# Two PSUM tiles per operation when the third layer splits its products into high and low parts

### Which function is being tuned?

```python
def _L2_gnn_ref(x, W, adj, bias):
    adj_0 = jnp.diag(jnp.diagonal(adj))
    adj_1 = jnp.triu(adj, k=1)
    adj_2 = jnp.tril(adj, k=-1)
    h = jnp.einsum('bjf,kfo->kbjo', x, W)
    out = jnp.einsum('ij,bjo->bio', adj_0, h[0]) + jnp.einsum('ij,bjo->bio', adj_1, h[1]) + jnp.einsum('ij,bjo->bio', adj_2, h[2])
    return out + bias[None, None, :]
...
x = _layernorm(x + _L2_gnn_ref(x, L2_gnn_W, adj, L2_gnn_bias), axis=-1)
```

### What was edited?

One ScalarE operation now rounds the high parts of two neighbouring tiles, and one VectorE operation subtracts both; each covers 2 tiles x 2 kinds x 128 columns. The first waits for both tiles' matmuls, the second for both tiles' scaling operations. The scaling stays one operation for each tile. TensorE's waits are as before, and the semaphores of both parts are now raised by two at a time.

```diff
+        def h_banks(t):
+
+            return psS[t % 4 // 2][:].rearrange("p (u x) -> p u x", u=2)[:, :, C:3 * C].rearrange(
+                "p u (k c) -> p u k c", k=2)
+
+        def h_part(t, k0, cs):
+
+            return H[:, k0:k0 + 2, t:t + 2, cs].rearrange("p k u c -> p u k c")
...
             def h_hi_diag(b, ts):
                 for t in ts:
                     cs = slice(b % 4 * C, b % 4 * C + C)
-                    act.wait_ge(h_ps, b * NT + t + 1)
-                    nc.scalar.copy(H[:, 0:2, t, cs],
-                                   h_bank(t)[:, C:3 * C].rearrange("p (k c) -> p k c", k=2)).then_inc(h_hi, 1)
+                    if t % 2 == 0:
+                        act.wait_ge(h_ps, b * NT + t + 2)
+                        nc.scalar.copy(h_part(t, 0, cs), h_banks(t)).then_inc(h_hi, 2)
                     nc.scalar.activation(slot(b)[:, t * P:(t + 1) * P], h_bank(t)[:, 0:C], ACT.Copy,
                                          scale=dcol[:, t:t + 1]).then_inc(h_r, 1)
...
             def h_low(b, ts):
-                for t in ts:
+                for t in ts[::2]:
                     cs = slice(b % 4 * C, b % 4 * C + C)
-                    dve.wait_ge(h_hi, b * NT + t + 1)
-                    dve.wait_ge(h_r, b * NT + t + 1)
-                    nc.vector.tensor_tensor(H[:, 2:4, t, cs],
-                                            h_bank(t)[:, C:3 * C].rearrange("p (k c) -> p k c", k=2),
-                                            H[:, 0:2, t, cs].bitcast(F32), ALU.subtract).then_inc(h_lo, 1)
+                    dve.wait_ge(h_hi, b * NT + t + 2)
+                    dve.wait_ge(h_r, b * NT + t + 2)
+                    nc.vector.tensor_tensor(h_part(t, 2, cs), h_banks(t), h_part(t, 0, cs).bitcast(F32),
+                                            ALU.subtract).then_inc(h_lo, 2)
```

### What does the profiler show before the change?

How to read it: one execution, slowest core, us unless ns; L and a number is a source line. 1 busy time by engine, 2 the same in 40 slices (tenths; PEclk the granted TensorE clock), 3 DMA queues, 4 the chain that set the end, 5 groups by cost and what they waited for, 6 DMA issues and landing times.

```text
span 804.1 us, 13201 instructions
## 1 busy us (share of the span) xinstructions
PE 757.0 (94%) x3654; PEld 564.3 (70%) x3654; DVE 612.0 (76%) x1585; ACT 565.5 (70%) x1229; POOL 242.7 (30%) x299
## 2 busy tenths in 40 slices
PE   7899999999999999999998889999599999999985
PEld 4676666666666658888446567667488888888874
DVE  2767786878778866777787978644897998999994
ACT  5968696877878675665845942741399898989883
POOL 0100000000000010000204732482356777868651
PEclk7999999999999999999998999999899999999998
DMA  8530110101000000000000000010000110110001
GB/s 297 213 103 7 47 53 0 52 0 52 3 23 26 1 0 1 0 0 1 1 1 0 1 1 1 27 52 2 1 23 17 54 41 18 48 42 24 14 28 39
DMA packets 22974, 26.44 MB, mean 33 GB/s; under 512 B 1168, under 2 KB 18832, under 8 KB 22928
## 3 DMA queue, kind: packets, MB, share of 16 engines
q1 hardware_dynamic: 22928, 25.90, 9.4%
HBM read 17.50 MB, written 4.19 MB: 27 GB/s over the span
## 4 chain that ended last, share of the span: by engine, by line
PE 33%; DVE 12%; ACT 8%; issue 7%; POOL 1%; DVEq 0%; ACTq 0%; POOLq 0%
PE psS L1123 7%; PE psO L689 6%; PE psS L1208 5%; PE psS L1154 3%; PE psT L625 3%; DVE arena L811 2%; ACT H L1316 2%; PE psS L651 1%; DVE arena L804 1%; ACT arena L712 1%; ACT arena L1318 1%; PE psB L609 1%; PE psT L1133 1%; DVE bnst L1493 1%; ACT arena L770 1%
## 5 line engine op out<-in xcount | busy, mean ns | idle before, releaser
L689 PE MATMUL psO<-arena 128*128 128x256 f32 x496 | 119.1, 383 | 6.3 <-ACT arena L738 4.6
L343 PE MATMUL psO<-arena 128*128 128x512 f32 x256 | 120.2, 593 | 0.0
L456 ACT COPY arena<-psT 128x512 f32<-128x512 f32 x128 | 68.8, 591 | 54.8 <-PE psT L327 54.7
L689 PEld LDWEIGHTS psO<-arena 128*128 128x128 f32 x496 | 89.8, 190 | 22.5 <-issue 8.7
L712 ACT ACTIVATE arena<-arena,negmax 128x1024 f32<-128x1024 f32 x64 | 75.1, 1174 | 31.4 <-DVE negmax L811 31.4
L984 POOL TENSOR_SCALAR negmax<-rowmax 128x1 f32<-128x1 f32 x64 | 12.8, 201 | 271.4 <-DVE rowmax L536 271.4
L530 DVE SCALAR_TENSOR_TENSOR arena<-psS,G 128x1024 f32<-128x1024 f32 x64 | 77.8, 1216 | 19.0 <-PE psS L294 15.2
L811 DVE CUSTOM_DVE_ANT_0 arena<-arena,G 128x1024 f32<-128x1024 f32 x64 | 89.0, 1391 | 0.0
L536 DVE CUSTOM_DVE_ANT_0 arena<-psS,arena 128x1024 f32<-128x1024 f32 x64 | 78.4, 1225 | 11.2 <-DVE arena L530 8.6
L461 ACT ACTIVATE arena<-arena,negmax 128x1024 f32<-128x1024 f32 x64 | 74.5, 1164 | 1.7 <-POOL negmax L984 1.7
L625 PE MATMUL psT<-ident,arena 128*128 128x128 f32 x512 | 67.4, 275 | 8.1 <-ACT arena L770 6.6
(11 more groups left out here) (190 smaller groups left out, 1506.7 us busy)
## 6 DMA issues: line engine op xcount, KB each, us to landing
arena<-xt_dram SPq DMA_DIRECT2D x8, 512.0 KB, 4.4
X<-adj_dram SPq DMA_DIRECT2D x4, 1024.0 KB, 10.2
X<-adjt_dram SPq DMA_DIRECT2D x4, 1024.0 KB, 8.1
X<-x_dram SPq DMA_DIRECT2D x8, 512.0 KB, 3.8
arena<-X SPq DMA_DIRECT2D x8, 512.0 KB, 2.9
out_dram<-arena SPq DMA_DIRECT2D x16, 256.0 KB, 2.3
wl2S<-wl_dram SPq DMA_DIRECT2D x1, 192.0 KB, 9.2
w1tS<-w1t_dram SPq DMA_DIRECT2D x1, 128.0 KB, 10.9
```

The costliest lines, as they stand in the source:

```text
L343: mm = nc.tensor.matmul(psO[:], hN[:, q, m, 0:C], PT[:, hq, m, :], start=(m == 0), stop=(m == NT - 1))
L689: mm = nc.tensor.matmul(o, hN[:, q, m, 0:C], PT[:, pair // 2, m, pair % 2 * 2 * P:(pair % 2 + 1) * 2 * P], start=(m == 0), stop=(m == NT - 1))
```

### How long did it take before?

| what | us |
|---|---|
| median of three runs | 805.61 |
| the profiled execution's own time | 805.84 |
| its span in the profile | 804.1 |
| PE busy in the span | 757.0 |
| DVE busy | 612.0 |
| ACT busy | 565.5 |
| POOL busy | 242.7 |

### What was predicted before the run?

The prediction took TensorE to set the pace in batches 4 to 7, with late PSUM banks now stopping it; 6 + 0.8 + 1.6, about 8.4 us, gave 814.0 us, range 809.5 to 817.5.

### What happened to the run time?

Run time went up by 1.8%.

The changed kernel takes 818.92 us (median of four runs, 818.48 to 819.67) against 804.73 us for the kernel before (four runs, 803.82 to 805.93). The ratio is 1.0177, with a 95% interval of 1.0163 to 1.0191: 14.2 us slower. The profiled execution of the changed kernel took 819.67 us, with a span of 817.9 us.

A forecast was written before the change was run, and what follows sets the result against it.

The forecast's parts named there:

- What bounds batches 4 to 7: Batches 4 to 7: TensorE sets the pace, its 32 tiles taking 21.3 us; cheaper ScalarE and VectorE operations buy nothing.
- The main cause: Batches 4 to 7: a pair's first bank returns too late, about 1.05 us more than TensorE needs for four tiles.
- The loop: From a pair's matmuls through high part, scalings and low part back to TensorE: 2.2 us before, 3.7 us after the change.
- The size in batches 4 to 7: Batches 4 to 7: up to seven late bank returns, 5 to 7.5 us, plus about 0.8 us for the last pair.
- the returns: Batches 4 to 7: up to seven late returns of banks to TensorE, 5 to 7.5 us, entered in the sum as 6.
- the last pair: End of batches 4 to 7: the last pair of tiles adds about 0.8 us ahead of the agg.
- its own 1.05: Batches 4 to 7: about 1.05 us by which the 3.7 us loop exceeds TensorE's need for four tiles.
- In batches 0 to 3 the other work of VectorE hides part of the loop: Batches 0 to 3: the delay is partly hidden, leaving 0.3 to 0.7 us per batch, 1 to 3 us in all.

### Why was the prediction too low?

The forecast was 814.0 us, 8.4 us above the kernel before; measured were 818.92 us, 14.2 above it.

**What bounds batches 4 to 7: right.** The prediction read that TensorE sets the pace there, with ScalarE and VectorE only keeping up. With eight PSUM banks in place of four in that stage, and all merged operations kept, TensorE ran without a pause and the stage took 22.8 us, as before the change, instead of 30.6; the whole kernel took 810.11 us.

**The main cause: right.** The kernel is slower because PSUM banks come back to TensorE too late: two tiles' banks are now handed on together. The first tile's bank now waits for the second tile's matmul, for the high parts of both, for a second scaling and for the low parts of both, while TensorE has only one other pair of banks to fill. The loop was forecast at 3.7 us for four tiles and measured 3.70. It is the waiting, and not the merging, that costs: with the waits of pairs but no operation merged the kernel took 819.23 us, the changed one 818.92, the one before 804.73. That rules out the wide operations, which took 0.58 us on ScalarE and 0.69 on VectorE.

**The size in batches 4 to 7: nearly right.** The forecast was 6 us for the returns and 0.8 for the last pair, together 6.8; measured 7.8. There were seven returns, the most that had been thought possible. The first cost 0.9 us and the other six 1.12 each, 3.70 less the 2.58 us in which TensorE does four tiles when nothing stops it; the prediction had taken 2.66 for these, from busy time, and put 6 us on the returns, less than seven times its own 1.05. That leaves 0.2 us for the last pair, which was mis-sized the other way.

**The step that failed: "In batches 0 to 3 the other work of VectorE hides part of the loop; I put 0.3 to 0.7 us on each batch."** It was put into the sum as 1.6 us and measured 4.9, 1.2 us for each batch in the mean. VectorE's other work hid the loop only where it had been late already. TensorE in batches 1 and 2 of the kernel before:

```profile
441.94 2.82 PE L1190 MATMUL psS<-wl2S,arena 128*128 128x384 f32 x8
445.45 2.82 PE L1190 MATMUL psS<-wl2S,arena 128*128 128x384 f32 x8 [0.69 <-DVE H L1479]
...
451.02 5.56 PE L1190 MATMUL psS<-wl2S,arena 128*128 128x384 f32 x16
```

In batch 1 the second four tiles already started 3.51 us after the first, as VectorE was late (in batch 3, 3.21 us); in batches 0 and 2 nothing stopped TensorE. In the changed kernel they start 3.70 to 3.74 us after the first in all four batches. So batches 1 and 3 grew by 0.7 and 1.0 us, and batches 0 and 2 by 1.7 and 1.5. In batch 2 of the kernel before it was 6.13 us from the first matmul to the norm that ScalarE does behind the eighth tile:

```profile
451.02:457.15 6.13, 6.13 (x25) 3.73 (x24) 5.44 (x29) 5.74 (x19) 3.88 (x3) 1.00 0.00 0
```

In the changed kernel a batch has two parts in that place, one for each four tiles (here batch 1; the first two numbers are the stretch and its length, then PE's busy time):

```profile
444.01:447.72 3.71, 2.83 (x10) 1.45 (x9) 2.83 (x17) 2.49 (x7) 3.71 (x3) 1.00 0.00 0
447.72:451.62 3.90, 3.90 (x20) 2.76 (x20) 3.15 (x11) 2.82 (x10) 0.15 (x1) 1.00 0.01 2
```

That is 7.61 us. The first part is the full loop of 3.7 us, as in batches 4 to 7, for VectorE had its statistics done and stood waiting for the pair:

```profile
446.88 0.69 DVE L1488 TENSOR_TENSOR H<-psS,H 128x512 fp32r<-128x512 f32 x1 [0.59 <-ACT arena L1327]
```

The second part ends in the chain that leads to the next batch: the last high parts, now 512 columns after the last matmul, and two scalings stand ahead of ScalarE's norms, 0.99 us where it was 0.53 for the last tile alone (450.63 to 451.62 us in the changed kernel, 456.62 to 457.15 before); the norms stand ahead of the transposes, and these ahead of the next matmuls. So the whole period of a batch grew from 8.5 us (the mean of three, 433.76 to 459.34) to 9.8, where the forecast, with 0.4 us on each batch, had counted on more than half of the loop's 1.05 us of delay being covered. With the low part done one tile at a time again, TensorE started the second four tiles of a batch 3.15 us after the first (441.76 to 444.91) instead of 3.71. The period of a batch was then 9.25 us, the four batches took 36.0 us instead of 38.1, and the kernel 813.08 us: they follow the return of the bank.

**Not in the prediction: the clock.** In the profiled execution of the changed kernel TensorE's granted clock fell behind the gap ahead of the first agg, and the first block of it took 5.95 us instead of 4.35. Busy us of the five engines, then the clock:

```profile
470.00:472.00 2.00, 0.14 (x1) 0.00 (x0) 1.74 (x5) 1.82 (x7) 0.58 (x1) 1.00 0.01 4
472.00:474.00 2.00, 1.73 (x4) 1.49 (x5) 0.17 (x1) 0.87 (x3) 2.00 (x2) 0.55 0.03 8
474.00:476.00 2.00, 2.00 (x7) 1.55 (x7) 0.00 (x0) 0.00 (x0) 0.96 (x1) 0.59 0.00 0
476.00:478.00 2.00, 2.00 (x10) 1.61 (x9) 0.00 (x0) 0.00 (x0) 0.00 (x0) 1.00 0.00 0
```

It is no part of the main cause. The kernel with the waits of pairs alone kept its clock in this place and was as slow.

**The sum.** The two stages give 4.9 + 7.8 = 12.7 us of the 14.2 between the medians. The last 1.5 us isn't assigned. The clock was worth 1.6 us in the profiled execution, but probably little in the median: its mean was 0.981 in that execution (819.67 us) and 0.989 in the other three (818.48 to 818.95). Seven more runs of the kernel before spread over 2.5 us (803.39 to 805.92), and against their median, 805.74, the changed kernel is 13.2 us slower. Of the 14.2 us the forecast had 8.4; 3.3 of what it lacked is batches 0 to 3, 1.0 batches 4 to 7.

**An earlier start of the low part, not tried.** In the merged form VectorE's subtraction waits for two scalings that read the same banks. Neither letting both read at once nor putting the scalings behind the subtraction was tried. The Trainium skill says on its page "PSUM — Partial Sum Buffer", under "PSUM bank collisions raise a hardware error", that two engines must not be in one bank and the same partitions at a time, reads among them. No run here shows it.

### What carries over to other kernels?

Before two operations are merged over two buffers of a ring, add up the loop of one buffer: producer, every reader, and the producer again. Merging makes the first buffer as late as the second and halves the number of turns that may be under way; if the loop then exceeds the time the producer needs for the whole ring, the excess is paid at every turn, and the cheaper readers give next to nothing of it back (here the loop was 3.74 us with nothing merged and 3.70 with both merged). Merge where the ring has room (here eight banks hid the same lateness altogether), or let the release stay with the single buffer; and a stage in which other work seems to cover the loop should be followed to the engine that waits, batch by batch, before a discount is taken for it.

### What did the runs show of the hardware?

The clock of TensorE fell in each of the six profiled executions, the kernel before among them, in or behind the same gap of 6.58 us in the fourth layer: the six microseconds around the matmuls behind it had a granted clock between 0.50 and 0.61. Behind the shorter gaps of 2.13 to 2.23 us ahead of an agg it fell in three cases of eight. The first block of the first agg took 5.95 us in the changed kernel and 5.96 with the low part done one tile at a time; it took 4.38 us with the waits of pairs and nothing merged, and 4.38 with eight banks, whose work is that of the changed kernel up to there. The page "TensorE: Matmul & The Clock Gate" of the Trainium skill says under "What's actually happening" that the number of matmuls run at the lower clock at the start of a kernel differs between runs of that kernel. Behind the gaps here the traces show the like: a gap of 2.13 us was followed by a block of 5.95 us in one execution and of 4.38 in another.

An operation that reads two neighbouring PSUM banks in one go has no price of its own here: the high part over two banks took 0.58 us on ScalarE, and the subtraction 0.69 us on VectorE. Other operations on 512 columns of one bank took as long in the kernel before: ScalarE's copies 0.58 us and VectorE's additions to X 0.69 us.
